# Multiplying with the routing weight on GpSimd instead of VectorE in the experts' own loop

### What does this kernel compute?

```python
logits = nf @ gate_weight.T + gate_bias
scores, idx = top_k(logits, 2)
w = softmax(scores)
combine = sum(one_hot(idx, E) * w[..., None], axis=-2)   # routing weight of each token and expert
p1 = einsum('bsh,eoh->bseo', nf, mlp1_weight) + mlp1_bias
g = minimum(p1[..., 0::2], 7.0)
lin = clip(p1[..., 1::2], -7.0, 7.0)
act = g * sigmoid(1.702 * g) * (lin + 1.0)
p2 = einsum('bsei,ehi->bseh', act, mlp2_weight) + mlp2_bias
combined = einsum('bseh,bse->bsh', p2, combine)          # the weighing
out = xc + combined
```

### What does the change do?

GpSimd's loop, which returned at once when there is no scan, now goes through the turns and multiplies `ex_a` with the broadcast weights; VectorE's operation is removed. The waits and the semaphore that is raised are the same.

```diff
@@ gpsimd, loop(b, bp)
+                def weigh_only(hf, it, par, first):
+                    ex_a = ex_sets[par][3]
+
+                    pool.wait_ge(wbc_loaded[par], (bp * 2 * ITS + hf * ITS + it) * 16 + 16)
+                    pool.wait_ge(a_ready, state(0, hf, it, par) + 1 + EX_CREDIT)
+                    pool.tensor_tensor(ex_a, ex_a, wbc[:, par:par + 1, :].broadcast_to([P, 2, HALF]),
+                                       ALU.mult).then_inc(aw_ready, 1)
+
                 if b is None:
-
+                    turns(pool, weigh_only)
                     return
@@ vector, expert_only
                     dve.scalar_tensor_tensor(ex_a, ex_l, 1.0 + LIMIT, ex_t, ALU.add, ALU.mult
                                              ).then_inc(a_ready, 1)
-
-                    dve.wait_ge(wbc_loaded[par], (bp * 2 * ITS + hf * ITS + it) * 16 + 16)
-                    dve.wait_ge(a_ready, n + 1 + EX_CREDIT)
-                    dve.tensor_tensor(ex_a, ex_a, wbc[:, par:par + 1, :].broadcast_to([P, 2, HALF]),
-                                      ALU.mult).then_inc(aw_ready, 1)
                     if second:
```

### Where does the old version spend its time?

How to read it: one execution, slowest core, us unless ns; L and a number is a source line. 1 busy time by engine, 2 the same in 40 slices (tenths; PEclk the granted TensorE clock), 3 DMA queues, 4 the chain that set the end, 5 groups by cost and what they waited for, 6 DMA issues and landing times.

```text
span 1729.5 us, 23066 instructions
## 1 busy us (share of the span) xinstructions
PE 1301.7 (75%) x5526; PEld 858.1 (50%) x5582; DVE 1422.6 (82%) x1837; ACT 915.2 (53%) x1353; POOL 959.4 (55%) x521
## 2 busy tenths in 40 slices
PE   6955555699767777799767777799857777798598
PEld 4424434466344544566334455576335545566376
DVE  7059999887599999887589999978489999962597
ACT  3244444323477767623477767613467767711464
POOL 1048888620479889620378978621288888720000
PEclk9986666699889989999979989999979988996699
DMA  6101111011111112020111111020201112010112
GB/s 215 61 26 37 36 38 48 25 37 34 56 43 55 41 63 67 7 74 32 51 49 41 51 61 55 25 75 7 77 31 55 55 37 79 24 49 1 55 49 67
DMA packets 53348, 86.13 MB, mean 50 GB/s; under 512 B 8245, under 2 KB 33986, under 8 KB 53259
## 3 DMA queue, kind: packets, MB, share of 16 engines
q1 hardware_dynamic: 49993, 82.89, 14.4%
q10 hardware_dynamic: 3266, 2.21, 0.4%
HBM read 74.51 MB, written 10.57 MB: 49 GB/s over the span
## 4 chain that ended last, share of the span: by engine, by line
PE 39%; POOL 19%; DVE 16%; issue 16%; ACT 7%; DMA 2%; DVEq 1%; ACTq 1%; SPq 1%; POOLq 0%
PE ps L1394 16%; POOL work L653 10%; DVE work L1252 6%; PE ps L1593 6%; DVE stage L1221 4%; PE ps L1615 4%; DVE xt L1252 3%; POOL work L630 3%; POOL stage L637 3%; POOL xt L653 3%; ACT ps L862 2%; PE ps L1389 2%; PE ps L1497 2%; PE ps L1565 2%; PE ps L1499 2%
## 5 line engine op out<-in xcount | busy, mean ns | idle before, releaser
L1593 PE MATMUL ps<-ident,work 128*128 128x128 f32 x1536 | 315.7, 330 | 285.1 <-DVE stage L1221 192.3
L1252 DVE TENSOR_TENSOR_SCAN work<-ps,work 128x1024 f32<-128x1024 f32 x192 | 438.1, 2284 | 23.4 <-ACT ps L862 21.5
L862 ACT ACTIVATE ps<-dt,a_neg 128x1024 f32<-128x1024 f32 x256 | 284.9, 1118 | 223.8 <-DVE work L1252 181.3
L1593 PEld LDWEIGHTS ps<-ident,work 128*128 128x128 f32 x1536 | 194.8, 162 | 415.3 <-DVE stage L1221 251.4
L653 POOL TENSOR_TENSOR work<-dtu,b_bc 128x1024 f32<-128x1024 f32 x128 | 299.0, 2364 | 64.5 <-PE ps L1593 50.2
L1221 DVE SCALAR_TENSOR_TENSOR stage<-ps,c_tok,stage 128x512 f32<-128x512 f32 x384 | 272.3, 734 | 16.2 <-PE ps L1593 13.9
L1615 PE MATMUL ps<-w,work 128*128 (+1 forms) x1024 | 269.0, 411 | 2.2 <-DVE work L1332 2.2
L1615 PEld LDWEIGHTS ps<-w,work 128*128 128x128 f32 x1024 | 215.3, 212 | 52.3 <-issue 9.8
L1565 PE MATMUL ps<-nfT,w 128*128 128x512 bf16 x456 | 155.3, 426 | 65.8 <-DVE work L1267 24.1
L653 POOL TENSOR_TENSOR work<-dtu,w_out 128x1024 f32<-128x1024 f32 x64 | 149.3, 2355 | 51.0 <-PE ps L1593 51.0
L637 POOL TENSOR_TENSOR stage<-stage,work 128x512 f32<-128x512 f32 x128 | 160.6, 1279 | 23.5 <-ACT work L873 23.5
(11 more groups left out here) (143 smaller groups left out, 1923.9 us busy)
## 6 DMA issues: line engine op xcount, KB each, us to landing
b_bc<-b_rows SPq DMA_DIRECT2D x32, 512.0 KB, 3.7
w_out<-b_rows SPq DMA_DIRECT2D x32, 512.0 KB, 3.9
wbc<-combine_rows SPq DMA_DIRECT2D x64, 256.0 KB, 3.4
stage<-in_x SPq DMA_DIRECT2D x8, 512.0 KB, 4.3
xt<-in_x SPq DMA_DIRECT2D x8, 512.0 KB, 5.7
x_rows<-xt SPq DMA_DIRECT2D x4, 1024.0 KB, 4.7
res<-x_rows SPq DMA_DIRECT2D x8, 512.0 KB, 4.0
out_x<-res SPq DMA_DIRECT2D x8, 512.0 KB, 3.3
```

The source lines that it names most:

```text
L862: act.activation(decay_in(d, bp is None), dt[:, d, :], ACT.Exp, scale=a_neg[:, bass.ds(it * 2 + (d * N + hf * (N // 2) + par), 1)]).then_i ...
L1252: dve.tensor_tensor_scan(h, decay_in(d, bp is None), h, 0.0, ALU.mult, ALU.add).then_inc(scan_done, 1)
L1593: mm = pe.transpose(ps[:, a % HT_BANKS, d * P:(d + 1) * P], slot(par, d)[:, a * P:(a + 1) * P], ident[:, :])
```

### How long did it take before?

| | value |
|---|---|
| time, median of 3 | 1732.9 us |
| profiled execution: time, span | 1731.34 us, 1729.5 us |
| TensorE busy (matmul) | 1301.7 us, 75% |
| VectorE busy | 1422.6 us, 82% |
| ScalarE busy | 915.2 us, 53% |
| GpSimd busy | 959.4 us, 55% |
| last loop, 1627 us to the end: TensorE, VectorE, ScalarE, GpSimd busy | 91.4, 84.3, 56.5, 0.0 of 102.5 us |
| granted TensorE clock, 1644 to 1711 us | 1.00 |

### Did it help?

The kernel now needs 0.72% more time.

The changed kernel takes 1745.63 us (median of 4 runs, 1745.45 to 1747.33) against 1733.32 us for the one before on the same chip: 12.3 us more, a ratio of 1.0072 with a 95% interval of 1.0054 to 1.0089. The prediction was 1739.2 us with a range of 1735.0 to 1744.5. The direction was right; the time lies 1.1 us above the range, and the loss is about twice the 6.3 us of the sum.

The account below looks back on a forecast made before the run. TensorE was taken to set the last loop's pace, with the added cost being latency: 1.1 + 4.2 - 0.1 + 1.1 us gave 6.3 us more, forecast 1739.2 us, range 1735.0 to 1744.5.

Parts of the forecast that it names:

- the 6.3 us of the sum: Last loop: 1.1 us at the second turn, five stalls of 0.84 (4.2 us), 0.1 back mid-loop, 1.1 at the end.
- TensorE sets the pace and VectorE waits for the tanh: Last loop: TensorE repeats every 5.18 us; VectorE, busy 5.05, starts after ScalarE's tanh, so losing 1.23 us brings no earlier start.
- a ring of two turns: Last loop: gate and linear products lead to the down product two turns on; a late one lengthens this by 0.84 us.
- the prediction's delay of 0.84 us in two turns: Last loop: multiplication 1.12 us longer, slack about 0.38, down product about 0.75 late, 0.84 with the cold start.
- The 0.1 us in that delay for TensorE's restart: Last loop, stalled down product: cold start of its weight load, estimated at 0.1 us.
- TensorE waits in every turn, which the prediction had excluded: Last loop: the other turn of each pair is shifted by the same stall and finds its operand ready.
- the two engines could slow each other: Last loop, where GpSimd's multiplication overlaps VectorE's next operations: possible loss above the sum; no size or separate chance given.
- the middle would give 0.1 us back: Middle of the last loop: VectorE reaches the half's closing copies sooner, saving 0.1 us.

### Why was the prediction right in direction and wrong in size?

**The main cause of the outcome.** In the last loop the result of a turn must reach TensorE within two turns, and before the change it came only 0.4 us ahead of the need. GpSimd's multiplication of 128x1024 f32 takes 2.35 us where VectorE's took 1.23. That makes the way longer twice over: by its own 1.1 us, and because it is still running when VectorE wants to start the next turn. VectorE's first operation, 0.69 us alone, then took 1.37 us, ending 0.54 us after GpSimd's. The turn went from 5.18 to 5.98 us and the kernel from 1733.3 to 1745.6 us. With GpSimd's multiplication cut to half the columns (1.27 us, the other half left unweighed) the turn was 5.18 us again and the kernel took 1732.7 us.

**That TensorE sets the pace and VectorE waits for the tanh: right.** VectorE was given 1.23 us a turn and could not use it; the trace after shows 31.7 us of idle time in front of its first operation, all of it ended by the tanh.

**That the cost is latency in a ring of two turns, 6.3 us in sum: right, and about the right size.** A down product that comes late moves the products of its turn, and these feed the down product two turns on, so a delay comes back once in two turns. With VectorE weighing as before and GpSimd merely holding the signal back for 1.1 us, the kernel took 1740.0 us, 7.4 more than before; with GpSimd's full multiplication and VectorE's first two operations writing to PSUM on half the columns, 1739.9 us, 6.5 more. Both have a turn of 5.63 us, where the prediction's delay of 0.84 us in two turns gives 5.18 + 0.84 / 2 = 5.60, and in both TensorE waits 0.6 us in every second turn, as was said. The 0.1 us in that delay for TensorE's restart shows too: the half of a down product took 1.99 us after a wait, else 1.89. In the changed kernel itself TensorE waits in every turn, which the prediction had excluded.

**That the two engines could slow each other: named, but priced at nothing. This is the step that failed.** The prediction mentioned it in one sentence as a way above the sum and gave it no term. Its size could have been put into the ring: 0.69 us more for the first operation, half of it per turn, 0.35 us; the measured turn is 5.98 against 5.63. In the traces, without the clock's part that is treated below, the last loop took 11.0 us more than before in the changed kernel, and 6.8 and 7.2 us more in the two kernels with the latency and without the hold-up: the hold-up is about 4 us of the loop's 12.7. By the kernels' times it is 5 to 6 us. The question that was not asked is what VectorE runs while the moved operation is still under way. In the kernel before, VectorE started its next turn 0.15 us after the weighing had ended at 1708.74; an operation 1.1 us longer had to overlap it:

```profile
1708.89 0.70 DVE L1318 TENSOR_SCALAR work<-work 128x1024 f32<-128x1024 f32 x1 [0.16 <-ACT work L950]
```

That the same multiplication ran beside VectorE in the loops with the scan in 2.35 us does not show that it is harmless: GpSimd's duration says nothing about whether VectorE waits for it. The scans there, which read PSUM, kept their 2.3 us in all 256 cases. But the trace of the kernel before did hold the sign. When a half is closed, VectorE adds two SBUF inputs; in the last loop this took 0.69 us, in a loop with the scan 2.09 us, started under a GpSimd multiplication and ending 0.54 us after it:

```profile
1016.62 2.35 POOL L653 TENSOR_TENSOR work<-dtu,b_bc 128x1024 f32<-128x1024 f32 x1
1017.42 2.09 DVE L1241 TENSOR_TENSOR res<-mix,res 128x512 f32<-128x512 bf16 x1
...
1724.96 0.69 DVE L1241 TENSOR_TENSOR res<-mix,res 128x512 f32<-128x512 bf16 x1
```

The Trainium skill, "SBUF — State Buffer", section "Who interferes with whom", names both kinds of VectorE operations that are held up; the runs agree with it for the `tensor_scalar` from SBUF to SBUF (1.37 us instead of 0.69), for a product of two SBUF inputs (1.73 instead of 1.22), and in that the `tensor_scalar` into PSUM, on half the columns, was not held up (0.69 under GpSimd's operation).

**That the middle would give 0.1 us back: it did, but a cost without a term followed.** TensorE's wait at the close of the first half went from 1.52 to 1.38 us. After it TensorE was granted 0.53 of its full clock for 3.4 us in the changed kernel, and the piece of the loop from the second half's bias product to the second gate and linear products behind it took 1.7 us more than before. The clock fell as well with GpSimd's full multiplication and VectorE's first operations into PSUM (1.5 us) and where GpSimd only held the signal back (2.9 us, and 3.0 with a longer hold). In the half-column kernel, where TensorE does not wait within the turns ahead of the close but for the second, that piece took 4.5 us as before. That the waits in the turns ahead bring the fall about fits all six traces, but no run isolates it.

**What stays open.** Which property of the operation into PSUM frees it from the wait was not separated: it writes to PSUM and has half the columns, for which it takes the same 0.69 us. How the 4 us of hold-up and the 1.7 us of the clock share out is from single profiled executions.

### What carries over to other kernels?

An engine's busy share says how much work it has, not how much latency a loop can bear: before moving an operation to an engine that is idle but slower, follow the result to the instruction that needs it and compare the slack (here 0.4 us) with the added duration (1.1 us). Then look at what the first engine runs while the moved operation is under way, since VectorE and GpSimd can hold each other up and the profile shows it as a longer duration, not as a wait. With a piece that fits into the slack, here half the columns with the other half left out, the slower engine cost nothing, and nothing was gained either, as VectorE was not the limit.

### What did the runs show of the hardware that was not expected?

- VectorE's `tensor_scalar` of 128x1024 f32 from SBUF to SBUF, 0.69 us alone, took 1.37 us when it started 0.83 us before the end of a GpSimd multiplication, and 2.15 us when it started 1.59 us before: each time it ended about 0.55 us after GpSimd. Started 0.14 us after GpSimd's end it took 0.69 us.
- It goes the other way too. In the changed kernel GpSimd's operation, usually 2.35 us, took 2.66 us where it began under a VectorE sum of two bf16 inputs, and the next VectorE sum (128x512, usually 0.69 us) took 2.72 us:

```profile
1691.56 0.68 DVE L1246 TENSOR_TENSOR mix<-mix,xc 128x1024 bf16<-128x1024 bf16 x1
1691.79 2.66 POOL L665 TENSOR_TENSOR work<-work,wbc 128x1024 f32<-128x1024 f32 x1 [3.69 <-DVE work L1335]
1692.28 2.72 DVE L1249 TENSOR_TENSOR res<-mix,res 128x512 f32<-128x512 bf16 x1
```

- A semaphore instruction without data work, whose wait is already met, costs GpSimd's queue about 0.1 us: 20 of them gave 2.11 us from the weighing to TensorE and 11 gave 1.25, (2.11 - 1.25) / 9 = 0.096 us each.
